# A three-layer interaction tower: five first-layer chunks in split form, lookups moved to later products, the dense part stacked

### What is the reference?

```python
e = stack([tbl_f[ids[:, f]] for f in range(39)], axis=1)      # 512 x 39 x 16
x0 = xk = e
for W in (f0, f1, f2):                # 1521 x 128, 4992 x 128, 4992 x 128
    z = einsum('bfd,bgd->bfgd', x0, xk).reshape(b, f * g, d)
    xk = einsum('bpd,pm->bmd', z, W)
    outs.append(xk)
z = concatenate(outs, axis=1).sum(-1)                           # 512 x 384
h = concatenate([z, dense_ctx], axis=1)                        # 512 x 400
h = maximum(h @ W_top1 + b_top1, 0)                             # 512
h = maximum(h @ W_top2 + b_top2, 0)                             # 256
y = h @ W_top3
```

### What was edited?

From group 4 on, five chunks (1 to 5) are split instead of two (2 and 5). Two slots hold the high and low parts in turn, so that ScalarE's rounding of a chunk waits for the chunk two splits ahead of it, not for the one just ahead. The chunks stand at more even places in TensorE's stream, for all groups from 2 on. From group 4 on, GpSimd's ten lookups for the next but one group, until now two behind each of the first five products, stand three behind products 3 and 4 and two behind products 5 and 6; the subtractions for chunks 1 to 3 stand ahead of product 0, those for 4 and 5 ahead of products 2 and 3. In the dense network the 16 dense rows are stacked three times (high times high, low times high, high times low), so that one fp32r matmul for each of the four output chunks takes them in; the part of the third layer's column of ones is split as well; the second dense layer's last chunk and the output are done in two halves. Weights of the dense network are loaded in smaller pieces and later, and the tiles `idx` and `e_tile` take less room.

```diff
 SPLIT_FROM = 4
-SPLIT = (2, 5)
-SPLIT_HI_AT = {(0, 2): 0, (2, 1): 1}
-SPLIT_LO_AT = {0: 0, 3: 1}
+SPLIT = (1, 2, 3, 4, 5)
+SPLIT_SLOTS = 2
+SPLIT_HI_AT = {(0, 0): 0, (0, 2): 1, (0, 5): 2, (1, 3): 3, (2, 0): 4}
+SPLIT_LO_AT = {0: (0, 1, 2), 2: (3,), 3: (4,)}
...
+PLACE_OF = 32
+DENSE_AT = (1, 3)
+DENSE_SPLIT_AT = (1, 3)
+
+
+
+
+LAYER1_AT = {(0, 4): 0, (0, 8): 1, (1, 4): 2, (1, 9): 3, (2, 4): 4, (2, 9): 5, (3, 4): 6}
 E_TURN_AT = (0, 2)
 FIRST_LAYER1_AT = {(2, 6): 0, (2, 8): 1, (3, 0): 2, (3, 2): 3, (3, 3): 4, (3, 5): 5, (3, 6): 6}
...
+        pair_his = (pair_hi[0:KC, :], cur_hi[0:KC, 2, :])
+        pair_los = (pair_lo[0:KC, :], cur_lo[0:KC, 2, :])
...
+        def slot_of(group, k):
+            return (splits(group, k) - 1) % SPLIT_SLOTS
...
-            sp.dma_start(wt1[:, :, :], w_top1[0:3 * M, :].rearrange("(c p) n -> p c n", p=P)).then_inc(weights_in, 16)
-            sp.dma_start(wt3[:, :], w_top3).then_inc(weights_in, 16)
-            sp.dma_start(bt1[:, :], b_top1).then_inc(weights_in, 16)
-            sp.dma_start(bt2[:, :], b_top2).then_inc(weights_in, 16)
+            sp.dma_start(wt1_sum[:, :], w_top1[0:M, :]).then_inc(weights_in, 16)
...
-            sp.dma_start(wt1_dense[0:NDENSE, :], w_top1[3 * M:, :]).then_inc(dense_in, 16)
-            sp.dma_start(dense[0:NDENSE, :], dense_t).then_inc(dense_in, 16)
+            for k in range(3):
+                at = slice(k * PLACE_OF, k * PLACE_OF + NDENSE)
+                sp.dma_start(wt1_dense[at, :], w_top1[3 * M:, :]).then_inc(dense_in, 16)
+                sp.dma_start(dense[at, :], dense_t).then_inc(dense_in, 16)
+            sp.wait_ge(gram_done, grams_through((NG - 1) * BATCHES - 1))
+            sp.dma_start(wt3[:, :], w_top3).then_inc(weights_in, 16)
+            sp.dma_start(bt1[:, :], b_top1).then_inc(weights_in, 16)
+            sp.dma_start(bt2[:, :], b_top2).then_inc(weights_in, 16)
             sp.wait_ge(cur2_made, HALVES * (NT - 1))
+            sp.dma_start(wt1_ones, w_top1[M:2 * M, :]).then_inc(ones_weights_in, 16)
             sp.dma_start(wt2, w_top2.rearrange("(c p) n -> p c n", p=P)).then_inc(top_in, 16)
-            sp.wait_ge(y_copied, 1)
+            sp.wait_ge(cur2_made, HALVES * NT)
+            sp.dma_start(wt1_z3, w_top1[2 * M:3 * M, :]).then_inc(z3_weights_in, 16)
+            sp.wait_ge(y_copied, 2)
...
             def split_pairs(group, k):
                 pool.wait_ge(pair_hi_made, splits(group, k))
-                nc.gpsimd.tensor_tensor(pair_lo[0:KC, :], rows[0:KC, 2 + SPLIT[k], :],
-                                        pair_hi[0:KC, :].bitcast(F32), ALU.subtract).then_inc(pair_lo_made, 1)
+                slot = slot_of(group, k)
+                nc.gpsimd.tensor_tensor(pair_los[slot], rows[0:KC, 2 + SPLIT[k], :],
+                                        pair_his[slot].bitcast(F32), ALU.subtract).then_inc(pair_lo_made, 1)
...
                 if i == SPLIT_FROM:
                     split_ws()
                 for c in range(NC1):
-                    if i >= SPLIT_FROM and c in SPLIT_LO_AT:
-                        split_pairs(i, SPLIT_LO_AT[c])
+                    if i >= SPLIT_FROM:
+                        for k in SPLIT_LO_AT.get(c, ()):
+                            split_pairs(i, k)
                     make_pairs(i + 1, c)
-                    for q in ahead[:2]:
+
+                    now = 2 if i < SPLIT_FROM else 0 if c < 3 else 3 if c < 5 else 2
+                    for q in ahead[:now]:
                         gather(i + 2, q)
-                    ahead = ahead[2:]
+                    ahead = ahead[now:]
+                assert not ahead
...
+            pool.wait_ge(ones_weights_hi, 1)
+            nc.gpsimd.tensor_tensor(ones_lo, wt1_ones, ones_hi.bitcast(F32),
+                                    ALU.subtract).then_inc(ones_weights_made, 1)
...
             def split_pairs(group, k):
                 c = SPLIT[k]
                 wait_pairs(act, group, c)
-                if k > 0:
-                    act.wait_ge(layer1_chunks, layer1_through(group, SPLIT[k - 1]))
+                if k >= SPLIT_SLOTS:
+                    act.wait_ge(layer1_chunks, layer1_through(group, SPLIT[k - SPLIT_SLOTS]))
                 elif group > SPLIT_FROM:
-                    act.wait_ge(layer1_chunks, layer1_through(group - 1, SPLIT[-1]))
-                nc.scalar.copy(pair_hi[0:KC, :], rows[0:KC, 2 + c, :]).then_inc(pair_hi_made, 1)
+                    act.wait_ge(layer1_chunks, layer1_through(group - 1, SPLIT[k - SPLIT_SLOTS]))
+                nc.scalar.copy(pair_his[slot_of(group, k)], rows[0:KC, 2 + c, :]).then_inc(pair_hi_made, 1)
 
...
                     if SPLIT_FROM <= i + 1 < NG and (q, r) in SPLIT_HI_AT:
                         split_pairs(i + 1, SPLIT_HI_AT[q, r])
+                    if i == NG - 1 and (q, r) == DENSE_AT:
+                        act.wait_ge(dense_in, 16 * 6)
+                        nc.scalar.copy(pair_hi[:, :], dense).then_inc(dense_hi_made, 1)
+                        nc.scalar.copy(pair_lo[:, :], wt1_dense).then_inc(dense_hi_made, 1)
...
-            for f in range(PLAIN, F):
+            for f in range(PLAIN, F + 1):
+                if f == PLAIN + 3:
+                    act.wait_ge(ones_weights_in, 16)
+                    nc.scalar.copy(ones_hi, wt1_ones).then_inc(ones_weights_hi, 1)
...
-            for c in range(H2 // P):
-                act.wait_ge(top2_done, c + 1)
-                nc.scalar.activation(h2[:, c, :], (et, ring(TAIL + 4))[c][:, :], ACT.Relu,
-                                     bias=bt2[:, c:c + 1]).then_inc(h2_made, 1)
-            act.wait_ge(top3_done, 1)
-            nc.scalar.copy(y_sb, l1[0:1, :]).then_inc(y_copied, 1)
+            act.wait_ge(top2_done, 1)
+            nc.scalar.activation(h2[:, 0, :], et[:, :], ACT.Relu, bias=bt2[:, 0:1]).then_inc(h2_made, 1)
+            for h in range(2):
+                act.wait_ge(top2_done, h + 2)
+                nc.scalar.activation(h2[:, 1, bhalf(h)], ring(TAIL + 4 + h)[:, bhalf(h)], ACT.Relu,
+                                     bias=bt2[:, 1:2]).then_inc(h2_made, 1)
+            for h in range(2):
+                act.wait_ge(top3_done, h + 1)
...
+            def split_dense():
+                dve.wait_ge(dense_hi_made, 2)
+                for split, raw, k in ((pair_hi, dense, 1), (pair_lo, wt1_dense, 2)):
+                    at = slice(k * PLACE_OF, (k + 1) * PLACE_OF)
+                    nc.vector.tensor_tensor(split[at, :], raw[at, :], split[at, :].bitcast(F32),
+                                            ALU.subtract).then_inc(dense_made, 1)
...
                 w_hi, w_lo = split_ws_of(ws_hi, k), split_ws_of(ws_lo, k)
-                hi, lo = pair_hi[0:KC, :], pair_lo[0:KC, :]
+                hi, lo = pair_his[slot_of(group, k)], pair_los[slot_of(group, k)]
                 nc.tensor.matmul(l1[:, :], w_lo, hi, start=first, stop=False)
                 nc.tensor.matmul(l1[:, :], w_hi, lo, start=False, stop=False)
                 nc.tensor.matmul(l1[:, :], w_hi, hi, start=False, stop=last).then_inc(layer1_chunks, 1)
...
-            top1(wt1[:, 0, :], z1[:, :], start=True)
-            pe.wait_ge(dense_in, 16 * 2)
-            top1(wt1_dense, dense, chunks=range(1))
+            top1(wt1_sum[:, :], z1[:, :], start=True)
             make_grams(NG * BATCHES - 1)
-            top1(wt1_dense, dense, chunks=range(1, H1 // P))
+            pe.wait_ge(dense_made, 2)
+            top1(pair_lo[:, :], pair_hi[:, :])
...
-            top1(wt1[:, 1, :], gram[:, F, :])
+            pe.wait_ge(ones_weights_made, 1)
+            pe.wait_ge(gram_hi_made, F - PLAIN + 1)
+            top1(ones_lo, cur_hi[:, F % 3, :])
+            top1(ones_hi, cur_hi[:, F % 3, :])
+            pe.wait_ge(gram_lo_made, F - PLAIN + 1)
+            top1(ones_hi, cur_lo[:, F % 3, :])
             pe.wait_ge(z3_copied, 1)
-            top1(wt1[:, 2, :], z3, stop=True)
+            pe.wait_ge(z3_weights_in, 16)
+            top1(wt1_z3, z3, stop=True)
             pe.wait_ge(top_in, 16)
-            for c in range(H2 // P):
+
+            for k in range(H1 // P):
+                pe.wait_ge(h1_made, k + 1)
+                last = nc.tensor.matmul(et[:, :], wt2[:, k, 0:P], h1[:, k, :], start=(k == 0),
+                                        stop=(k == H1 // P - 1))
+            last.then_inc(top2_done, 1)
+            for h in range(2):
                 for k in range(H1 // P):
-                    pe.wait_ge(h1_made, k + 1)
-                    if c == 1 and k == 0:
-                        pe.wait_ge(gram_copied, NG * BATCHES * RT - RT // 2)
-                    last = nc.tensor.matmul((et, ring(TAIL + 4))[c][:, :], wt2[:, k, c * P:(c + 1) * P], h1[:, k, :],
+                    last = nc.tensor.matmul(ring(TAIL + 4 + h)[:, bhalf(h)], wt2[:, k, P:2 * P], h1[:, k, bhalf(h)],
                                             start=(k == 0), stop=(k == H1 // P - 1))
                 last.then_inc(top2_done, 1)
```

(49 more changed lines are left out.)

### What does the profiler show before the change?

How to read it: one execution, slowest core, us unless ns; L and a number is a source line. 1 busy time by engine, 2 the same in 40 slices (tenths; PEclk the granted TensorE clock), 3 DMA queues, 4 the chain that set the end, 5 groups by cost and what they waited for, 6 DMA issues and landing times.

```text
span 627.1 us, 10225 instructions
## 1 busy us (share of the span) xinstructions
PE 607.1 (97%) x2953; PEld 463.8 (74%) x2953; DVE 552.3 (88%) x1186; ACT 521.2 (83%) x1708; POOL 348.9 (56%) x308
## 2 busy tenths in 40 slices
PE   0899999999999999999999999999999999999998
PEld 0786777777777777777777777777777777776673
DVE  3597989899999999998999999999999899988880
ACT  2386888898888888889988898988898988999572
POOL 6784848486757475746576574847474330236300
PEclk9999999999999999999999999999999999999999
DMA  5654222323223232232322232222223110401000
GB/s 159 180 150 128 85 63 81 78 69 89 59 70 71 56 80 60 67 72 55 72 56 66 60 74 69 65 61 66 73 54 72 53 47 5 167 4 33 1 1 0
DMA packets 69998, 43.46 MB, mean 69 GB/s; under 512 B 48531, under 2 KB 55123, under 8 KB 69814
## 3 DMA queue, kind: packets, MB, share of 16 engines
q1 hardware_dynamic: 63098, 38.96, 22.2%
q0 software_dynamic: 5120, 1.29, 2.4%
q10 hardware_dynamic: 1724, 2.56, 1.3%
HBM read 39.44 MB, written 2.07 MB: 66 GB/s over the span
## 4 chain that ended last, share of the span: by engine, by line
PE 72%; POOL 10%; DMA 6%; ACT 4%; SPq 3%; issue 2%; DVE 1%; DVEq 0%; POOLq 0%
PE l L867 17%; PE l L869 16%; PE l L868 16%; PE l L797 8%; POOL looked L461 5%; ACT prod L605 4%; POOL rows L470 4%; DMA rows<-scratch 3%; PE l L823 2%; PE l L887 2%; DMA scratch<-looked 2%; DMA looked<-table,idx 1%; PE l L911 1%; PE l L908 1%; PE l L909 1%
## 5 line engine op out<-in xcount | busy, mean ns | idle before, releaser
L605 ACT ACTIVATE prod<-l,e_tile 128x128 f32<-128x128 f32 x1536 | 449.7, 517 | 37.3 <-PE l L869 29.8
L867 PE MATMUL l<-w_lo,cur_hi 128*128 128x512 f32 (+1 forms) x640 | 283.8, 443 | 1.6 <-issue 1.0
L869 PE MATMUL l<-w_hi,cur_hi 128*128 128x512 f32 (+1 forms) x640 | 247.1, 386 | 0.0
L868 PE MATMUL l<-w_hi,cur_lo 128*128 128x512 f32 (+1 forms) x640 | 246.9, 386 | 0.0
L706 DVE TENSOR_REDUCE cur<-prod 128x64 f32<-128x1664 f32 (+1 forms) x128 | 234.6, 1834 | 0.7 <-POOL prod L515 0.7
L736 DVE SCALAR_TENSOR_TENSOR acc<-l,e_tile,acc 128x128 f32<-128x128 f32 x704 | 201.2, 342 | 25.9 <-PE l L869 25.7
L470 POOL TENSOR_TENSOR rows<-rows 117x512 f32<-117x512 f32 x105 | 135.8, 1297 | 103.1 <-DMA rows<-scratch 101.8
L461 POOL DMA_INDIRECT looked<-table,idx x150 | 145.8, 972 | 35.9 <-issue 31.7
L867 PEld LDWEIGHTS l<-w_lo,cur_hi 128*128 128x128 f32 x640 | 120.2, 188 | 43.2 <-ACT prod L605 10.6
L868 PEld LDWEIGHTS l<-w_hi,cur_lo 128*128 128x128 f32 x640 | 120.5, 188 | 39.1 <-issue 19.5
L869 PEld LDWEIGHTS l<-w_hi,cur_hi 128*128 128x128 f32 x640 | 120.1, 188 | 24.6
(11 more groups left out here) (73 smaller groups left out, 306.5 us busy)
## 6 DMA issues: line engine op xcount, KB each, us to landing
rows<-scratch SPq DMA_DIRECT2D x120, 234.0 KB
looked<-table,idx POOLq DMA_INDIRECT x160, 2.5
rows<-f SPq DMA_DIRECT2D x1, 2496.0 KB, 9.6
e_block<-e_tile SPq DMA_DIRECT2D x128, 9.8 KB
rows<-scratch_first SPq DMA_DIRECT2D x12, 117.0 KB
gram<-f SPq DMA_DIRECT2D x1, 1344.0 KB, 9.7
scratch<-looked SPq DMA_DIRECT2D x15, 72.0 KB, 2.3
gram<-f ACTq DMA_DIRECT2D x1, 768.0 KB, 4.8
```

Source lines behind the costliest of these rows:

```text
L605: last = nc.scalar.activation(prod[:, par, :, r * FB + j], bank[:, j * M:(j + 1) * M], ACT.Copy, scale=e_tile[:, i % 2, q, f:f + 1])
L867: nc.tensor.matmul(out, hi, w1_lo[:, cols], start=True, stop=False)
L868: nc.tensor.matmul(out, lo, w1_hi[:, cols], start=False, stop=False)
L869: nc.tensor.matmul(out, hi, w1_hi[:, cols], start=False, stop=True).then_inc(layer2_bank, 1)
```

### How long did it take before?

| what | value |
| --- | --- |
| time, median of 3 runs | 629.05 us (628.47 to 629.16) |
| time of the profiled execution | 628.96 us |
| its span | 627.1 us |
| granted TensorE clock, mean | 1.0 |
| PE busy | 607.1 us (97%) |
| DVE busy | 552.3 us (88%) |
| ACT busy | 521.2 us (83%) |
| POOL busy | 348.9 us (56%) |
| chain that ended last | PE 72%, POOL 10%, DMA 6%, ACT 4% |

### What was expected?

A loop through GpSimd of 36.0 us a group was to outlast TensorE's 33.8: +17 us in ten groups, less about 2 slack, 1 in groups without lookups and 2.4 in the tail, sum +12: 641 us, 80% range 619 to 649.

### What happened to the run time?

The kernel now needs 3.3% more time.

| | before | after |
| --- | --- | --- |
| time, median | 629.11 us (628.47 to 631.80) | 649.84 us (646.09 to 655.08) |
| ratio, 95% interval | | 1.033 (1.030 to 1.036) |
| time of the profiled execution | 628.96 us | 655.08 us |
| its span | 627.1 us | 653.3 us |
| PE busy | 607.1 us (97%) | 610.8 us (93%) |

The profiled execution of after is the longest of its six; what follows splits up its 26.2 us of extra span. The median's 20.7 us have no trace of their own.

A forecast was written before the change was run, and what follows sets the result against it.

The forecast's parts named there:

- a serial loop: From a group's last lookup through transfers and GpSimd to the next last lookup: 36.0 us, more than TensorE's 33.8.
- about 2 is slack at the loop's start: Where the loop begins: about 2 us of slack, taken off the ten groups' 17 us.
- 1.7 us for each of ten groups: Ten groups with lookups ahead: each lengthens by 1.7 us, 17 us in all.
- last lookup to field load: First part of the loop: from 301.98 to the load of the fields at 307.72, 5.7 us.
- from there to chunk 2's product: Two shifted loads, eight block copies and chunk 2's load: 11.3 us, within 17 us from lookup to product.
- from that product to the next last lookup: Last part of the loop, on GpSimd: products, splits and nine lookups of 1.25 us, 19 us.
- four products and two splits: GpSimd work, with nine lookups, between chunk 2's product and the next last lookup: splits 1.3 us, together 19 us.
- The saving by three more split chunks: First layer on TensorE: about 0.49 us less a group, 5.9 us in twelve groups.
- The tail: Dense part in four steps of 0.23 us, ones column from 3.4 to 2.8 us: about 2.4 us less.
- The stretch of somewhat under two groups before it: Groups without lookups, before the tail: 1 us comes back.

### Why the change is slower than forecast, and where the prediction failed

**The main cause, which was forecast.** The change moved each group's ten lookups behind GpSimd's later products, and so closed a serial loop: last lookup, write to the scratch, load of the fields, two shifted loads, eight block copies, load of chunk 2, its product on GpSimd, the remaining products and lookups. With only the lookups put back the changed kernel took 625.86 us, 24 us less than its 649.84; with only the lookups moved the old kernel took 650.63 us; with only the block copies issued last the changed kernel took 629.94 us. So the order of the lookups makes the whole loss, and the block copies between the loads are the link that makes it dear.

**The step that failed: "about 2 is slack at the loop's start".** The prediction took 2 us off for it without a reason, and there was no slack. In the kernel before, the chain that ended last runs over GpSimd until 159.90 us, in the first group with split chunks (products cut into a high and a low part), so that GpSimd had nothing to spare when the loop began:

```profile
157.50 0.94 POOL looked L461
158.46 1.30 POOL pair_lo L481
159.90 0.47 PE l L805
```

With only the lookups moved, each of the ten groups was 2.2 us longer, 22.2 in all, and nothing came off. In the profiled execution of the change the entry into split form, this first group, even cost 5.6 us (40.53 us from one transpose of the fields to the next, 34.93 before). GpSimd subtracts five weight blocks (2.1 us) in front of the first product's low part, TensorE waits 3.5 us (0.5 before), and then runs for 6 us at a granted clock of 0.50, so that its work in this group takes 2.5 us more. From -2 to +5.6 is 7.6 us, the largest miss in the sum of this execution. The five blocks alone do not make it. The last lookup ahead of them came at 136.17 us here, at 135.33 with the lookups put back and at 133.86 with the block copies last; TensorE then waited 3.5, 2.6 and 1.0 us, and the entry cost 5.6, 3.1 and nothing.

**The term that was too small: 1.7 us for each of ten groups.** It was 2.1, 20.8 us in all and not 17. The loop took 36.4 us (nine of ten turns) where 36.0 had been forecast. By its parts: last lookup to field load 5.7 forecast, 5.9 measured; from there to chunk 2's product 11.3 and 11.6; from that product to the next last lookup 19 and 18.9. In the first part the write to the scratch landed after 2.0 us in one turn and after 3.5 in another; in the second the block copies held SyncE for 5.2 us in some turns and for up to 6.1 in others. The count of "four products and two splits" in the last part was wrong by name (from the start of chunk 2's product it is five products and one subtraction), which changes no sum, but made the forecast for the lookups moved alone too low (640 against 650.63 us).

**The saving by three more split chunks: 0.49 us a group forecast, 0.28 measured.** With the lookups put back a group takes 34.00 us on average and not 33.8 (34.28 before). TensorE's busy time fell by the 0.49, to 33.79 us; but in each of the ten groups it now waits 0.2 us once for VectorE or ScalarE, where it was busy throughout before.

**The rest.** The tail from the first product of the dense network on fell from 54.3 to 52.7 us, 1.6 against 2.4 forecast. The stretch of somewhat under two groups before it did not give 1 us back but cost 1.4 (62.49 us for 61.07); what of that comes from the extra copies for the dense part in it was not tried apart.

**The sum for the profiled execution:** entry +5.6, ten groups +20.8, the stretch to the tail +1.4, tail -1.6: +26.2 us of span, where -2, +17, -1 and -2.4 had been forecast. The last three alone come to 20.6 us, close to the median's 20.7; whether the entry cost less in the other executions no trace shows. The direction and the mechanism held; 641 us was too low, and the range's upper end, 649, lay just under the measured 649.84. The loop's parts had been read from the rows of one group; each tenth of a microsecond in the loop is a microsecond in the time.

The Trainium skill, in "DMA: Bandwidth & Descriptors", section "Rules for kernel authors", says to issue a transfer early, compute, and wait late, so that its fixed cost overlaps. The runs agree where something long stands behind the transfer: issued late, the same lookups cost 24 us with the eight block copies between the loads (649.84 against 625.86 us), and 4 with the copies issued last (629.94 us).

### What carries over to other kernels?

When work is moved on an engine that is only half busy (GpSimd, 56%), add up the loop it closes and not its busy time: from the moved instruction through every transfer and queue back to itself, against the period of the busiest engine. In-order queues belong in that sum: eight unrelated copies in SyncE's stream were 5.2 us of a 36.4 us loop whose allowance was 34. Overlap that exists only because two streams happen to run side by side can be missing from the rows of waits: TensorE's waits for a subtraction were 0.5 us before the lookups were moved and 20.9 after.

### What did the runs show that was not expected?

A wait can cost TensorE more than its length. After the wait of 3.5 us at the entry the granted clock was 0.50 of full, the lower of the two levels (1.2 GHz of 2.4), from 145 to 151 us, and steps took 0.43 us and not 0.23. In later groups it was not the length of the wait alone that decided: after one of 2.10 us at 214 us the clock fell to 0.54 in the next 2 us, after one of 2.57 at 287 us it stayed at 1.00 (290 to 294 us). In the groups that the loop paces this cost little: the four of the nine later turns in which the clock fell took 36.7 us on average, the other five 36.2, and single turns differ by more (35.5 to 37.3).

The Trainium skill, in "TensorE: Matmul & The Clock Gate", section "HAM oscillation — how this bites in real kernels", describes a kernel whose waits for DMA bring TensorE back to the lower clock in every pass. The trace agrees in part: here the waits were for GpSimd, and the clock fell in the first turn and in four of the nine later ones (0.95 over the turn at 323.20 us), where it was 1.00 in a group of the kernel before.
